# Summing two more heads' gathered rows with TensorE in a fused two-layer network

**Profiler page.** One profiled execution on the slowest core, in us unless ns is written; L12 is line 12 of the kernel. 1 busy time (PEld: TensorE's weight loads), 2 busy tenths in 40 slices (PEclk: granted clock), 3 DMA queues, 4 the chain that ended last, 5 costly groups with the idle time before them and its releaser, 6 DMA issues. The chain is left out here.

```text
span 10619.1 us, 139592 instructions
## 1 busy us (share of the span) xinstructions
PE 7402.7 (70%) x35648; PEld 5560.8 (52%) x35648; DVE 6622.2 (62%) x37390; ACT 4738.7 (45%) x14413; POOL 7898.2 (74%) x8211
## 2 busy tenths in 40 slices
PE   4666766777677677666677676777766766767767
PEld 3555555555555555555555555555555555555555
DVE  6666666666666666666566666666666666666652
ACT  2444444444444444444444444444444444444443
POOL 5777777777777777777777777777777777777773
PEclk7878888788888878888887888888888888887877
DMA  3333333333333333333333333333333333333331
GB/s 110 105 105 106 104 106 106 104 106 105 105 106 105 105 105 104 106 106 105 106 105 105 106 104 106 105 105 106 105 105 106 105 105 105 104 106 105 104 105 46
DMA packets 430997, 1102.53 MB, mean 104 GB/s; under 512 B 135360, under 2 KB 168128, under 8 KB 430336
## 3 DMA queue, kind: packets, MB, share of 16 engines
q0 software_dynamic: 393216, 1074.27, 34.7%
q1 hardware_dynamic: 37312, 24.28, 0.8%
HBM read 1093.81 MB, written 4.19 MB: 103 GB/s over the span
## 5 line engine op out<-in xcount | busy, mean ns | idle before, releaser
L381 POOL DMA_INDIRECT ring<-table,idx_g x7656 | 7386.2, 965 | 2348.0 <-issue 2289.1
L447 PE MATMUL G<-ring,diag 128*128 128x256 f32 x12288 | 4038.6, 486 | 2514.7 <-DMA ring<-table,idx_g 2150.0
L447 PEld LDWEIGHTS G<-ring,diag 128*128 128x128 f32 x12288 | 2807.2, 239 | 3471.4 <-DMA ring<-table,idx_g 2590.3
L759 ACT ACTIVATE diag<-ident,w_g 128x128 f32<-128x128 f32 x6144 | 1949.4, 391 | 1544.7 <-PE G L447 1542.4
L1053 DVE SCALAR_TENSOR_TENSOR junk<-iota,posf,ci 128x54 f32<-128x54 f32 x7680 | 1564.1, 271 | 11.3
L1088 DVE SCALAR_TENSOR_TENSOR kv_g<-ring,w_g,kv_g 128x256 f32<-128x256 f32 x1920 | 928.3, 484 | 198.3 <-DMA ring<-table,idx_g 142.1
L1266 DVE COPY idx_g<-idx_a 128x128 uint32<-128x128 uint32 x64 | 15.9, 248 | 1064.1 <-issue 1018.8
L1053 DVE DVE_READ_ACCUMULATOR junk<-iota,posf,ci 128x1 f32 x7680 | 614.1, 80 | 0.0
L381 POOL DMA_INDIRECT ring<-table,idx_l x512 | 483.8, 945 | 155.9 <-issue 133.1
L970 DVE FIND_INDEX8 topi<-top,sims 128x8 uint32<-128x128 f32 x2048 | 557.6, 284 | 0.0
L775 ACT ACTIVATE catt<-catt,cnm 128x128 f32<-128x128 f32 x1024 | 395.8, 387 | 319.5 <-DVE cnm L1133 173.3
(11 more groups left out here) (252 smaller groups left out, 11140.4 us busy)
## 6 DMA issues: line engine op xcount, KB each, us to landing
ring<-table,idx_g POOLq DMA_INDIRECT x7656
ring<-table,idx_l POOLq DMA_INDIRECT x512
params_sb<-params SPq DMA_DIRECT2D x1, 6010.0 KB, 17.6
ax<-x SPq DMA_DIRECT2D x64, 64.0 KB
aadj<-adj SPq DMA_DIRECT2D x64, 64.0 KB, 2.5
cadj<-adj SPq DMA_DIRECT2D x64, 64.0 KB
out<-dres SPq DMA_DIRECT2D x64, 64.0 KB
ring<-factors SPq DMA_DIRECT2D x1, 1024.0 KB, 7.8
```

What stands on the lines that cost most here:

```text
L381: pool.indirect_dma_start(out=m.ring[:, n % RING, k, :], out_offset=None, in_=dram["table"], in_offset=bass.IndirectOffsetOnAxis(ap=column ...
L447: last = pe.matmul(m.G0[:, 0:ROW], m.diag[:, groups_before(h, r) % DIAGS, k, :], m.ring[:, n % RING, k, :], start=(r == 0 and k == 0), sto ...
L759: last = act.activation(m.diag[:, before % DIAGS, k, :], m.ident[:, :], ACT.Copy, scale=m.w_g[:, at:at + 1])
```

**Starting point.**

| what | value |
|---|---|
| time, median of 3 runs | 10644.01 us (10642.91 to 10645.81) |
| span of the profiled execution, first to last instruction | 10619.1 us |
| TensorE matmul busy | 7402.7 us, 70% |
| VectorE busy | 6622.2 us, 62% |
| ScalarE busy | 4738.7 us, 45% |
| GpSimd busy | 7898.2 us, 74% |
| DMA share of 16 engines' span | 34.7% on the gather queue |
| mean granted TensorE clock | 0.811 of full speed |

**Task.**

```python
kv_scores, indices = _pk(x, Wq_pk, pk_keys)      # 8 heads x 16 rows for each node
ind = indices + offsets[None, None, :, None]
k = jnp.einsum('bnhk,bnhkd->bnhd', kv_scores, keys_table[ind])
v = jnp.einsum('bnhk,bnhkd->bnhd', kv_scores, values_table[ind])
```

**Change tried.** No head is left to VectorE. The list of its heads becomes empty, so TensorE, ScalarE and the counts of the ring follow from the same code as for the other heads. ScalarE makes the first diagonals of a turn ahead of slot 0. In the second turn alone, VectorE waits until the first six groups, whose gathers read the list of the first graph's rows, have landed, before it overwrites that list.

```diff
-VECTOR_HEADS = (0, 2)
+VECTOR_HEADS = ()
...
                 copy(m.kv_c[:, HEADS - 1, :], m.G0[:, 0:ROW]).then_inc(s["hand_kv"], 1)
+            if do_g:
+                for slot in range(G_LAG - DIAG_AHEAD, 0):
+                    diagonals(slot)
             for slot in range(SLOTS):
                 if do_g:
                     diagonals(slot)
...
                 if slot == FINAL + HEADS // 2 * FINAL_SLOTS:
                     chain.ready()
 
+                    if finish:
+                        for n in range(EARLY):
+                            dve.wait_ge(s["gathered"][n], gathered_by(g, n))
                     rest = 2 * TOPK if fold else 0
                     step(dve.tensor_copy(m.idx_a[:, rest:], m.chosen[:, :, :].rearrange("p h k -> p (h k)")[:, rest:]))
```

**Predicted.** GpSimd's issue of gathers was taken as the bound; VectorE's gain lay off the path, and TensorE and ScalarE had room. The terms summed to 0 us, give or take turn ends: 10642 us, range 10605 to 10700 us.

**Outcome.** Change in run time: -0.68%.

The changed kernel took 10570.12 us (median of 4 runs, 10566.64 to 10576.10) against 10643.46 us for the kernel before (4 runs): a ratio of 0.9932, 95% interval 0.9918 to 0.9946, so about 73 us faster.

A forecast was written before the change was run, and what follows sets the result against it.

The forecast's parts named there:

- The bound: GpSimd's issue of gathers was said to bound the kernel: 1.27 us a gather, 163 us for a turn's 128.
- its freed time: VectorE loses 32 operations of 484 ns a turn, 15.5 us, claimed to be on no path that sets the end.
- the added work: Per turn TensorE gains 32 products, about 16 us, and ScalarE 32 diagonals, 12.5 us; both were said to have room.
- The step that failed: VectorE's accumulation beside GpSimd's gathers was claimed not to stretch them: the gather at 5113.02 us took the usual 0.95 us.
- The feared way to a slower kernel: At a turn's end, TensorE finishing 1.3 us later would cost that in 62 turns, about 10725 us; slower had chance 0.18.
- one such start: At a turn's start the gap before GpSimd's gather was 0.32 us against 0.30 us inside it: hardly any wait.

**Why the prediction was wrong.**

No gain was forecast, as the work that moves was held to lie on no path that sets the end. The bound was named rightly. GpSimd's issue of gathers (indirect DMAs of 128 rows each) sets the time, before and after: 128 gathers a turn, which is the work on one graph, each about 0.95 us and 0.3 us to the next. At one turn's end in each trace VectorE had 17.42 us of idle time before the change and 17.70 us after it, so its freed time was on no path that sets the end. TensorE and ScalarE took up the added work and hardly held the gathers back: GpSimd's gaps between gathers grew by 5.9 us in all.

The step that failed is the sentence that VectorE's accumulation, the multiply-adds for heads 0 and 2, did not stretch the gathers. It put this term of the sum at 0 us; the multiply-adds held gathers for 48.0 us. The sentence rested on a single gather, at 5113.02 us, which took 0.95 us while multiply-adds ran. The first of these began at 5112.66 us and ended at 5113.14 us, 0.12 us into that gather, just before the gather would have met it; the next began after the gather. That was a meeting that did not cost anything, and it was taken for all 1920. The mean of 965 ns beside a usual 0.95 us said that some gathers are longer: 19 ns over the usual 946 ns, in each of the 7656 gathers of that row, is about 145 us, twice what the change moved.

The main cause of the 73 us, shown for 48.0 us of held gathers, is this. A gather on GpSimd is held up when a VectorE operation with two SBUF operands has begun about 0.1 us before the gather or earlier and still runs 0.13 us after the gather's start; the gather then becomes longer by the time from there to the operation's end. The multiply-adds of heads 0 and 2 were such operations, reading a gathered row and the running sum, both from SBUF. The change removed them. It is shown from both sides: with VectorE still summing the two heads but the running sum in PSUM, one SBUF operand instead of two, the kernel took 10574.85 us against 10617.32 us for the kernel before on that chip; with 30 useless two-operand multiply-adds a turn put into the changed kernel, on data other than the gathered rows, it took 10614.92 us; with useless one-operand maxima in the same places it took 10579.88 us.

The Trainium skill states this in "SBUF — State Buffer", section "Who interferes with whom": "A DVE instruction with two SBUF inputs contends with a GpSimd instruction that reads SBUF", since the second input comes through a read interface that the two engines share. The traces agree: 282 gathers that met a running multiply-add took 1098 ns on average, and with the sum in PSUM 338 took 945 ns. The Trainium skill adds in "SBUF — State Buffer", section "SBUF: two separate sides", that whichever of the two starts first has the shared ports for the whole instruction and the other waits. For a multiply-add that came first the traces agree, as the gather waited to its end. For a gather that came first they do not, and the measurement decides: 679 multiply-adds that ran wholly inside a gather took 482 ns on average, none over 487 ns, against a median of 485 ns for all. That the gather reads its index column in SBUF about 0.13 us after its start, and only then can be held, would fit; no run moved the index elsewhere, so it is not shown.

The sum, from the profile before and a second profile of the changed kernel, both with a usual gather of 946 ns (it was 949 ns in the first profile of the changed kernel): the excess of the gathers, their time above the usual one, fell from 150.8 to 70.3 us, by 80.5 us, and GpSimd's gaps grew by 5.9 us, which makes 74.6 us; the stretch from the first to the last gather fell by 74.3 us. Of the 80.5 us, 48.0 us lay under the multiply-adds. The rest lay under other two-operand operations of VectorE that no longer meet the gathers as badly: two products of the last stage went from 25.6 to 1.8 us, its convolution from 14.1 to 2.6 us, while others stayed. Of the convolution's 14.1 us, 6.1 us lay in 13 gathers that waited on to the end of a multiply-add behind it. Here are the two products before, GpSimd first:

```profile
5030.96 1.28 POOL L381 DMA_INDIRECT ring<-table,idx_g  x1 [0.30 <-issue]
5032.54 1.12 POOL L381 DMA_INDIRECT ring<-table,idx_g  x1 [0.30 <-issue]
```

```profile
5030.73 0.68 DVE L1231 TENSOR_TENSOR dyg<-dz,dfd 64x512 f32<-64x512 f32 x1
5031.44 0.68 DVE L1233 TENSOR_TENSOR dyg<-D,dyg 64x512 f32<-64x512 f32 x1
5032.16 0.68 DVE L1236 TENSOR_TENSOR dyg<-dyg,dstn 64x512 f32<-64x512 f32 x1
```

And after the change:

```profile
5180.64 0.99 POOL L381 DMA_INDIRECT ring<-table,idx_g  x1 [0.30 <-issue]
5181.94 0.95 POOL L381 DMA_INDIRECT ring<-table,idx_g  x1 [0.30 <-issue]
```

```profile
5180.94 0.68 DVE L1237 TENSOR_TENSOR dyg<-dz,dfd 64x512 f32<-64x512 f32 x1
5181.65 0.68 DVE L1239 TENSOR_TENSOR dyg<-D,dyg 64x512 f32<-64x512 f32 x1
5182.37 0.68 DVE L1242 TENSOR_TENSOR dyg<-dyg,dstn 64x512 f32<-64x512 f32 x1
```

Before, the first and the third product, two SBUF operands each, run across the early part of a gather and hold it. After, the first begins 0.30 us into a gather, and only the second lies across the next start: it reads D from PSUM and does no harm. That part of the gain is a matter of how the operations fall between the gathers; why they fall better was not tested. It can go either way: with the useless maxima in the changed kernel these two products held gathers for 30.8 us, more than the 25.6 us before the change.

The feared way to a slower kernel, a TensorE that ends its turn later and so delays the first gather of the next, would show as a longer wait at the start of a turn. This wait grew, but little. GpSimd's waits for the fresh index list at the start of a turn, in these lines of the waits (us in total, times, longest), before and after:

```profile
POOL ring L381 <- DVE idx_g L1266: 26.9, 37, 1.5
```

```profile
POOL ring L381 <- DVE idx_g L1272: 38.1, 42, 1.5
```

The prediction read one such start, with a gap of 0.32 us, for all; in 37 turns before the change the index list came last of all that the gather waits for. The change added 11.2 us in this profile and 7.1 us in the second one (34.0 us), the usual 0.3 us of each wait included, about a tenth of what the gathers gave back. Whether TensorE is what makes the list later is not shown.

**What to carry to other kernels.**

Where one engine issues without a pause and its instructions have one usual length, the amount by which their mean exceeds that length, times their number, is the most that can be gained by removing what holds them up. Before an engine's work is called off the path, sort the longer instructions over the whole trace by what ran on the other engines as they began. Work of VectorE with two SBUF operands beside gathers on GpSimd had a price here though VectorE had time to spare; an operand in PSUM in place of one in SBUF took the price away and moved no work to another engine.

**What the runs showed of the hardware.**

A hold-up depends on a few hundred nanoseconds of alignment: the same multiply-add costs a gather 245 ns when it starts 125 to 100 ns ahead of it, and nothing when it starts 95 to 75 ns ahead (43 gathers, none over 948 ns). What counts is where the operands lie: with two in SBUF gathers that met a multiply-add took 1098 ns, with one of the two in PSUM 945 ns. Undisturbed gathers differed in length between two comparisons of the same kernels: the changed kernel's was 949 ns in one profile and 946 ns in another, and its time 10570.12 us with the one and 10544.76 us with the other, while the ratio to the kernel before stayed within its interval (0.9932 and 0.9925).
